# Prologue of a language-model tower: turning batch 0's first tiles on TensorE

## The edit

Batch 0's x, its second softmax and its `n` are turned by TensorE into PSUM; ScalarE takes the high half from there and VectorE the low one. Step -1 is dissolved: its work (queries and values of batch 0, the tower of batch 1, the embedding of batch 2) is written out in the prologue, with the x of batch 1 sent earlier and its convolution before `n` of batch 0 is turned. Step 0 is written out for TensorE with query tiles in the order 1, 2, 3, 0. The bias products, key row and cutting of the feed-forward weights take new places, the comparison's result goes to another buffer, and at the end of the kernel two transposes go ahead of two stores. Semaphore counts are shifted accordingly; the guards in `step` that only step -1 needed are gone.

```diff
@@ sync @@
-            spill_x(0)
-            move_x(0)
             sp.dma_start(w_out_sb[:, :, :], ...).then_inc(out_loaded, 16)
...
             turn_sel(0, 0)
...
-            turn_sel(0, 1)
             spill_x(1)
             move_x(1)
             turn_sel(1, 0)
-            for j in range(NT):
-                turn_n(0, 0, j)
...
             turn_last_n2(0)
             turn_last_n2(1)
+            turn_last_n2(2)
             store(B - 2, 0, 0)
-            turn_last_n2(2)
+            turn_last_n2(3)
             store(B - 2, 0, 1)
-            turn_last_n2(3)
@@ gpsimd @@
             gather(2)
-            sel_rest(0, 1)
             sel_rest(1, 0)
-            for j in range(NT):
-                n_rest(0, j)
@@ tensor @@
             key_query_merge(1)
+            pe.wait_ge(xe_ready, 1)
+            for c in range(NT):
+                last = nc.tensor.transpose(fr[1][:, half(c)], xe[:, c, :], ident[:, :])
+            last.then_inc(first_x_turned, 1)
             key_query_merge(2)
             pe.wait_ge(small_split, 2)
             convolution(0)
-            key_query_merge(3)
+            key_query_merge(3, (0, 1))
+            pe.wait_ge(h_x_ready, 1)
+            conv_transpose(0, 0)
+            key_query_merge(3, (2, 3))
             extension(0, 0)
-            conv_transpose(0, 0)
             pe.wait_ge(out_loaded, 48)
             value_out_merge(0)
-            ... (all five bias products)
+            pe.wait_ge(softpos_step[1], SOFTPOS_STEPS)
+            for c in range(NT):
+                last = nc.tensor.transpose(fr[1][:, half(c)], chan[1][:, c, :], ident[:, :])
+            last.then_inc(first_sel_turned, 1)
             value_out_merge(1)
             extension(0, 1)
             value_out_merge(2)
-            ... (key row product into mm[4])
             value_out_merge(3)
+            convolution(1)
+            def turn_first_n(j):
+                pe.wait_ge(n_ready, j + 1)
+                if j == 0:
+                    pe.wait_ge(merged_split, NT + 2)
+                if j == 3:
+                    pe.wait_ge(first_nt_split, 1)
+                for c in range(NT):
+                    last = nc.tensor.transpose(mm[FIRST_NT_BANK[j]][:, half(c)], n[:, j, half(c)], ident[:, :])
+                last.then_inc(first_nt_turned, 1)
+            pe.wait_ge(wide_ready, 8)
+            turn_first_n(0)
+            query_bias(0)        # 4 matmuls of one column each
+            turn_first_n(1)
+            query_bias(1)
+            turn_first_n(2)
+            query_bias(2)
+            turn_first_n(3)
+            query_bias(3)
+            ... (product for bqbk)
+            extension(1, 0)
+            conv_transpose(1, 1)
+            pe.wait_ge(merged_split, 2 * NT)
+            ... (key row product into mm[2])
             pe.wait_ge(bias_ready, 2)
             ... (attention bias product)
+            queries(0, 0, 0)
+            queries(0, 0, 1)
+            queries(0, 0, 2)
             pe.wait_ge(abs_ready, 1)
             pe.wait_ge(bias_ready, 3)
             ... (sum of the feed-forward weights' magnitudes)
+            extension(1, 1)
+            queries(0, 0, 3)
+            pe.wait_ge(q_split, 4)
+            values(0, 0, 0)
+            pe.wait_ge(tern_step, 1)
+            for j in range(1, NT):
+                values(0, 0, j)
...
-            pe.wait_ge(merged_split, 2 * NT)
-            pe.wait_ge(tern_step, 1)
-            step(-1, 1, S=False, G=False)
-            step(0, 0, G=False)
+            convolution(2)
+            scores(0, 0, 0)
+            scores(0, 0, 1)
+            extension(2, 0)
+            conv_transpose(2, 0)
+            scores(0, 0, 2)
+            scores(0, 0, 3)
+            pe.wait_ge(v_split, 4)
+            queries(1, 1, 1)
+            pe.wait_ge(prob_ready, 1)
+            queries(1, 1, 2)
+            pe.wait_ge(prob_ready, 2)
+            queries(1, 1, 3)
+            extension(2, 1)
+            pe.wait_ge(prob_ready, 4)
+            queries(1, 1, 0)
+            attend(0, 0)
+            pe.wait_ge(q_split, 8)
+            for j in range(1, NT):
+                attend(0, j)
+            for j in range(NT):
+                if j > 0:
+                    pe.wait_ge(h1_ready, j)
+                values(1, 1, j)
@@ scalar @@
+            act.wait_ge(first_x_turned, 1)
+            nc.scalar.activation(x_hi[:, PAD:], fr[1][:, :], ACT.Copy)
+            nc.scalar.activation(h[0][:, X_BLK, :], fr[1][:, :], ACT.Copy).then_inc(h_x_ready, 1)
             channel_exp(0, 0)
-            store_x(0, 0)
             sel_half(0, 0)
             store_conv(0, 0)
...
             store_ext(0, 0, 0)
+            act.wait_ge(first_sel_turned, 1)
+            nc.scalar.activation(sel_t_hi[1][...], fr[1][:, :], ACT.Copy).then_inc(first_sel_high, 1)
             merged_half(vo_hi, 0, NT)
+            store_ext(0, 0, 1)
+            store_x(1, 1)
+            channel_exp(1, 0)
+            ln1_guess(0)
             merged_half(vo_hi, 1, NT)
             for j in range(NT):
                 ln1_normalise(0, 0, j)
             merged_half(vo_hi, 2, NT)
-            for j in range(NT):
-                n_half(0, j)
             merged_half(vo_hi, 3, NT)
+            sel_half(1, 0)
+            store_conv(1, 1)
+            for j in range(NT):
+                act.wait_ge(first_nt_turned, j + 1)
+                nc.scalar.activation(nt_hi[0][:, :, half(j)], mm[FIRST_NT_BANK[j]][...], ACT.Copy
+                                     ).then_inc(first_nt_high, 1)
+            ... (step -1's exponentials, halves, queries, n of batch 1, x of batch 2, values)
@@ vector @@
+            ... (b_wide and the small weights' low halves ahead of embed(0))
             embed(0)
             channel_shift(0, 0)
+            dve.wait_ge(h_x_ready, 1)
+            nc.vector.tensor_tensor(out=x_lo[:, PAD:], in0=fr[1][:, :], in1=x_hi[:, PAD:],
+                                    op=ALU.subtract).then_inc(x_split, 1)
             channel_softmax(0, 0)
...
             ln1_finish_stats(0)
+            x_rest(1)
             ln1_scale(0)
             merged_rest(vo_lo, vo_hi, 1, NT)
             channel_softmax(1, 0)
             ... (sum of magnitudes of the feed-forward weights; merged_rest 2 and 3)
+            for j in range(NT):
+                dve.wait_ge(first_nt_high, j + 1)
+                nc.vector.tensor_tensor(out=nt_lo[0][:, :, half(j)], in0=mm[FIRST_NT_BANK[j]][...],
+                                        in1=nt_hi[0][:, :, half(j)], op=ALU.subtract).then_inc(first_nt_split, 1)
+            ... (q_bias, bqbk; embed(2), statistics and softmax 2 of batch 1, softmax 1 of batch 2)
+            for j in range(NT):
+                query_row_term(0, j)
+            for j in range(NT - 1):
+                query_rest(0, j, j)
+            ... (wscale)
+            dve.wait_ge(h_ext_ready, 4)
+            ln1_stats(1, CEXT_BLK)
+            ln1_finish_stats(1)
+            query_rest(0, NT - 1, NT - 1)
+            ln1_scale(1)
+            x_rest(2)
+            ... (comparison of the feed-forward weights)
+            value_rest(0, 0)
+            ... (ternary weights)
+            for j in range(1, NT):
+                value_rest(0, j)
```

More of the change, by code:

```diff
@@ L176, in lm_tower @@
         rows_gathered = sem("rows_gathered")
+        first_x_turned = sem("first_x_turned")
+        first_sel_turned = sem("first_sel_turned")
+        first_sel_high, first_sel_split = sem("first_sel_high"), sem("first_sel_split")
+        first_nt_turned = sem("first_nt_turned")
+        first_nt_high, first_nt_split = sem("first_nt_high"), sem("first_nt_split")
         xe_ready = sem("xe_ready")
@@ L445, in n_rest @@
             def n_rest(g, j):
-                pool.wait_ge(n_high, 4 * g + (j + 1))
-                if j == 0 and not early(g, 1):
-                    pool.wait_ge(nt_landed, 128 * g)
+                pool.wait_ge(n_high, 4 * g + (j - 3))
+                if j == 0 and not early(g, 2):
+                    pool.wait_ge(nt_landed, 128 * g - 128)
                 nc.gpsimd.tensor_tensor(out=n_lo[:, j, :], in0=n[:, j, :], in1=n_hi[:, j, :],
@@ L566, in extension @@
             def extension(g, w):
-                pe.wait_ge(sel_landed[w], 32 * g + 32)
+                if w == 1 and early(g, 1):
+                    pe.wait_ge(first_sel_split, 1)
+                else:
+                    pe.wait_ge(sel_landed[w], 32 * (g + 1 - w))
                 if w == 0:
@@ L621, in ffn, with key_query_merge @@
                 last.then_inc(f_ready, 1)
-            def key_query_merge(c):
+            def key_query_merge(c, tiles=range(NT)):
                 pe.wait_ge(qk_loaded[c], 32)
-                for j in range(NT):
+                for j in tiles:
                     last = nc.tensor.matmul(mm[j][:, :], w_qkv_sb[:, c, half(j)], w_qkv_sb[:, NT + c, :],
@@ L644, in _, with query_bias @@
             convolution(0)
-            key_query_merge(3)
+            key_query_merge(3, (0, 1))
```

(197 more changed lines are left out.)

195 lines of the change are left out of this document (89 added, 106 removed).

## The computation

```python
# B, T = 32, 512; 128 embedding channels
x = emb_table[ids] * sqrt(128) + position_table            # (B, T, 128)
x = transpose(x, (0, 2, 1))                                # (B, 128, T)
xc = causal_conv3(x, conv_w) + conv_b
def softpos(x, spos):                                      # along the 128 channels
    return concat([x, einsum('bjt,jk->bkt', softmax(x, axis=1), spos)], axis=1)
h = concat([softpos(x, spos0), softpos(xc, spos1)], axis=1)      # (B, 512, 512)

n = layernorm(h)
q, k, v = split(n @ w_qkv.T + b_qkv)
h = h + softmax(q @ k.T / sqrt(512)) @ v @ w_out.T + b_out

scale = mean(abs(w_ffn))
tern = clip(round(w_ffn / scale), -1, 1)
h = h + layernorm(h) @ (tern * scale).T + b_ffn
```

## Where the time went without the edit

| what | value |
|---|---|
| median of 3 runs | 1753.49 us (1752.01 to 1757.22) |
| profiled execution: its own time | 1757.81 us |
| profiled execution: span | 1756.0 us |
| TensorE matmul busy | 1722.2 us, 98% |
| VectorE busy | 1233.6 us, 70% |
| ScalarE busy | 912.7 us, 52% |
| GpSimd busy | 981.7 us, 56% |
| mean granted TensorE clock | 0.991 |
| chain that ended last | TensorE 88%, VectorE 4%, ScalarE 2%, issue 2%, DMA 2% |

### Profiler output for the unedited kernel

The page is one execution under the profiler, slowest core; times in us unless marked ns, Lnnn a source line. Parts: engine busy times, 40 slices in busy tenths (PEclk is TensorE's granted clock), DMA queues, the critical chain, the costliest instruction groups (busy, mean ns, idle before and its releaser), DMA issues.

```text
span 1756.0 us, 28684 instructions
## 1 busy us (share of the span) xinstructions
PE 1722.2 (98%) x7898; PEld 787.4 (45%) x7898; DVE 1233.6 (70%) x2940; ACT 912.7 (52%) x1771; POOL 981.7 (56%) x874
## 2 busy tenths in 40 slices
PE   7889999999999999999999999999999999999998
PEld 3334444444444444444444444444444444444443
DVE  4767667777677777666777766777767777766654
ACT  2346555455555545645454555545555554565533
POOL 3345656556565655555656565655656565554434
PEclk8889999999999999999999999999999999999999
DMA  6234444444444453444445344444444445444334
GB/s 195 66 67 81 113 105 111 108 107 100 100 115 105 108 119 82 108 109 111 104 114 118 73 116 105 110 105 117 91 100 114 106 110 116 87 106 103 93 76 102
DMA packets 537061, 183.17 MB, mean 104 GB/s; under 512 B 494656, under 2 KB 511552, under 8 KB 537024
## 3 DMA queue, kind: packets, MB, share of 16 engines
q1 hardware_dynamic: 532928, 174.34, 43.0%
q0 software_dynamic: 4096, 8.40, 2.1%
HBM read 23.21 MB, written 41.94 MB: 37 GB/s over the span
## 4 chain that ended last, share of the span: by engine, by line
PE 88%; DVE 4%; ACT 2%; issue 2%; DMA 2%; SPq 1%; POOL 0%; POOLq 0%; DVEq 0%; ACTq 0%
PE mm L550 23%; PE mm L551 23%; PE mm L552 23%; PE mm L618 6%; PE mm L619 6%; PE fr L560 1%; PE fr L561 1%; PE fr L562 1%; PE mm L634 1%; PE fr L574 1%; PE fr L576 1%; PE fr L575 1%; PE fr L583 1%; ACT w_sb L842 0%; DMA sel_t_lo<-sel_n_lo 0%
## 5 line engine op out<-in xcount | busy, mean ns | idle before, releaser
L463 POOL TENSOR_TENSOR n_lo<-w_sb,n_hi 128x512 f16<-128x512 f32 x128 | 148.2, 1158 | 232.5 <-ACT n_hi L849 232.3
L456 POOL TENSOR_TENSOR w_sb<-w_sb 128x512 f16<-128x512 f32 x128 | 151.7, 1185 | 197.2 <-ACT w_sb L871 197.1
L853 ACT ACTIVATE q_hi<-mm,q_bias 128x512 f16<-128x512 f32 x128 | 88.0, 687 | 251.8 <-PE mm L552 251.8
L550 PE MATMUL mm<-nt_hi,m_hi 128*128 128x512 f16 x512 | 195.9, 383 | 6.5 <-DMA nt_lo<-n_lo 3.8
L550 PE MATMUL mm<-vo_hi,nt_hi 128*128 128x512 f16 x512 | 195.3, 381 | 6.5 <-DVE q_lo L1076 6.5
L551 PE MATMUL mm<-nt_lo,m_hi 128*128 128x512 f16 x512 | 195.9, 383 | 0.0
L552 PE MATMUL mm<-nt_hi,m_lo 128*128 128x512 f16 x512 | 195.8, 382 | 0.0
L551 PE MATMUL mm<-vo_lo,nt_hi 128*128 128x512 f16 x512 | 195.2, 381 | 0.0
L552 PE MATMUL mm<-vo_hi,nt_lo 128*128 128x512 f16 x512 | 195.1, 381 | 0.0
L550 PE MATMUL mm<-v_hi,pt_hi 128*128 128x512 f16 x512 | 194.1, 379 | 0.8 <-DMA pt_lo<-w_sb 0.8
L550 PE MATMUL mm<-nt_hi,q_hi 128*128 128x512 f16 x512 | 194.0, 379 | 0.0
(11 more groups left out here) (133 smaller groups left out, 3390.8 us busy)
## 6 DMA issues: line engine op xcount, KB each, us to landing
out_h<-res SPq DMA_DIRECT2D x64, 256.0 KB, 2.7
out_h<-w_sb SPq DMA_DIRECT2D x64, 256.0 KB, 2.6
x_turn<-x_blk SPq DMA_DIRECT2D x32, 256.0 KB, 2.2
x_t<-x_turn SPq DMA_DIRECT2D x128, 64.0 KB, 2.7
w_sb<-in_w_qkv SPq DMA_DIRECT2D x8, 256.0 KB, 4.6
gathered_sb<-in_emb,idx POOLq DMA_INDIRECT x128
nt_hi<-n_hi SPq DMA_TRANSPOSE x128, 2.3
nt_lo<-n_lo SPq DMA_TRANSPOSE x128, 2.3
```

The lines of the kernel that those rows point to most:

```text
L456: nc.gpsimd.tensor_tensor(out=p_lo[:, j, :], in0=prob[:, j, :], in1=p_hi[:, j, :], op=ALU.subtract).then_inc(p_split, 1)
L463: nc.gpsimd.tensor_tensor(out=n2_lo[:, j, :], in0=n2[:, j, :], in1=n2_hi[:, j, :], op=ALU.subtract).then_inc(n2_split, 1)
L550: nc.tensor.matmul(dst[:, :], a_hi(c), b_hi(c), start=(c == 0), stop=False)
L853: nc.scalar.activation(q_hi[:, j, :], mm[QUERY_BANK[j]][:, :], ACT.Identity, bias=q_bias[:, j:j + 1]).then_inc(q_high, 1)
```

## Timing with the edit

Faster: a run takes 1.2% less time than it did.

The changed kernel took 1733.2 us (median; 1732.5 to 1735.1) beside 1753.4 us before it: a ratio of 0.9879, with a 95% interval from 0.9861 to 0.9897, so 21 us less, give or take 3. The profiled spans are 1732.8 and 1756.0 us, 23.2 us apart.

What follows compares the result with a forecast made beforehand. TensorE, busy for 98% of the span, was taken to bound the kernel, leaving only prologue losses to win. Idle 15.6 + clock 9 - transposes 3.6 = 21.0 us, from 1753.5 to 1732.5 us, range 1724 to 1745.

Steps and rivals of the forecast that it cites:

- Batch 0's x turned on TensorE, 6.6 us of wait to be won with some clock: Prologue: TensorE's 6.6 us wait for batch 0's low half of x, nearly all expected back.
- n, 3.8 us of wait that turning it on TensorE would remove: Prologue: TensorE's 3.8 us wait for the last transposed piece of n, nearly all expected back.
- which takes the round trips through DMA out of the first waits: Prologue: claimed effect of turning batch 0's x, second softmax and n on TensorE; waits of 6.6 and 3.8 us.
- The 6.5 us ahead of the values, of which about 2 would stay because VectorE is busy: Prologue: wait for VectorE's last query split; about 2 us stay, as splits, row terms and batch 1's normalisation remain.
- New waits of 2 us in the prologue (value weights, ScalarE's store of batch 1's x): Prologue: perhaps 2 us lost to the value weights and the store now ahead of batch 0's normalisation.
- The clock, 9 us: First three waits' stretches: 9 us won of the 10.2 us of clock lost, as one-column bias products remain.
- the transposes, 3.6 us: Added TensorE work: six groups of four transposes, 0.6 us each, 3.6 us in all.
- the three waits: Prologue waits for x, n and last query split: clock averages 0.83, 3.4 us per 20 us stretch, 10.2 in all.
- Step 0, the 2.7 us that its new order would gain: Step 0: three query tiles fill TensorE's wait for the last softmax exponential; all 2.7 us expected back.

## Afterwards

### Why the prediction was right, and where its terms were wrong

**The total.** 1732.5 us were forecast and 1733.2 measured, inside the range of 1724 to 1745. By spans, 21.0 us were forecast and 23.2 measured. That closeness is partly luck: for the prologue (all that TensorE does before step 0, the first step that makes scores) the prediction's terms come to 18.3 us, and it gained 25; for step 0 it counted on 2.7 us, and it lost 4.3; the last 20 us, which the prediction left out, gained 2.2.

**The main cause of the measured outcome** is that TensorE reaches step 0 at 80.8 us instead of 105.8, 25 us earlier, and it has two parts of unlike size. The new order of the work alone brings 15 us of this: with x, the second softmax and n all turned by DMA again but the order kept, step 0 starts at 90.7 us and the kernel takes 0.9930 of the time before. It took away the wait for n (3.8 us), most of the one for the last query split (6.5 us, 1.6 left) and 6.7 us of low clock. With that order in place, the early x brings 8.6 us: with x alone sent through DMA again, the first queries start at 66.1 us instead of 57.6, and the ratio rises from 0.9879 to 0.9927.

**Batch 0's x turned on TensorE, 6.6 us of wait to be won with some clock: right.** The wait came back as 7.6 us when x went by DMA, with the low clock behind it, 8.6 us in all.

**n, 3.8 us of wait that turning it on TensorE would remove: right in size, wrong in cause.** The wait is gone, but with n turned by DMA it stays away: the first queries start at 57.44 us with the DMA and 57.55 without, and the kernel takes 0.9876 of the time before against 0.9879. The new order puts 15.6 us of other TensorE work between n and the queries (bias products, key row, attention bias, batch 1's first extension), and the last DMA transpose of n lands 1.2 us before the queries need it. So the step that failed is "which takes the round trips through DMA out of the first waits" as the source of these 3.8 us: that reason holds for x only.

**The 6.5 us ahead of the values, of which about 2 would stay because VectorE is busy: the size was right (1.6 us stay), the reason wrong.** What held the split was its place in VectorE's queue and not the amount of work. The last query split stood behind an operation of 128x4 elements (the first of the scaling of batch 1's normalisation) that took 5.22 us, from 86.04 to 91.26 us, while GpSimd made four additions from 86.32 to 91.23 us. The changed kernel calls the split ahead of that operation. This swap alone, in the kernel before, starts the values at 88.0 us instead of 92.6 and takes 0.9973 of the time. With GpSimd's additions moved instead, the operation takes 0.16 us. The Trainium skill, page "SBUF — State Buffer", section "SBUF: two separate sides", says that VectorE and GpSimd share one pair of SBUF ports by an exclusive lock, that whichever starts first has it for its whole instruction, and that a VectorE operation with two SBUF inputs needs it against a GpSimd operation that reads SBUF. The trace agrees that the operation is blocked, with 5.22 us beside GpSimd and 0.16 us without it. It differs in the extent: the operation stood still through four GpSimd instructions and not one, and by the profile, whose times for GpSimd are rough, it had started 0.28 us before the first of them.

**New waits of 2 us in the prologue (value weights, ScalarE's store of batch 1's x): they did not come.** TensorE waits 4.7 us for its first weights, where it waited 5.1 before, and 1.6 us for the split, nothing else before step 0. In all, 17.4 us of idle time went there (23.7 to 6.3), where 12.9 had been counted. The prediction left out two small waits of 0.8 and 0.9 us as well.

**The clock, 9 us, and the transposes, 3.6 us.** TensorE's time outside waits up to step 0 fell from 82.0 to 74.5 us, for the same matmuls and 24 transposes more. The transposes add 2.6 us from start to start (six groups of 0.43), not 3.6: the page's lengths overlap the next instruction. So the clock gave about 10.1 us (7.5 + 2.6), near the 9 forecast, but two errors cancel in that. Behind each of the three waits the low clock cost about 2.6 us of work and not 3.4, since part of it passed while TensorE stood still: behind the last query split, for example, 15 products took 5.85 us (92.57 to 98.42) and would have taken 3.2 at the spacing of 0.22 us. And the prediction counted nothing for 40 to 60 us, where TensorE never waited and the granted clock was 0.83 too, behind the one-column bias products; with the change it was 0.91 there, and 2 us came from that stretch.

**Step 0, the 2.7 us that its new order would gain: wrong.** The wait for the fourth exponential is gone, and one of 6.4 us for batch 2's transposed softmax stands in its place, with 0.83 of the clock around it. With the old order put back, TensorE waits 6.2 us for that exponential and starts the attention at 114.2 us, against 114.1. The prediction took the old wait as it was and left out what the change puts on VectorE ahead of the scores. Before, VectorE made the ternary feed-forward weights at 64.3 to 68.5 us, long before step 0, and its first maximum of the scores came 4.7 us behind the start of step 0, with a wait for TensorE. The change puts these two passes (4.5 us) at 80.6 to 85.6 us, into the start of step 0; VectorE works without a gap up to that maximum, which now comes 8.3 us behind the start. That is 3.6 of the 4.3 us that go back here; the other 0.7 are lost between it and the attention. An early arrival of TensorE is not the cause: with x by DMA again TensorE reaches step 0 8.6 us later, with all three tiles by DMA 9.9 us later, and it waits the same 6.4 us both times. And in the kernel before with the query split moved up it arrives 5.7 us earlier and waits 2.7 us as before. That the weights' place is the cause is read from these traces; no kernel with the weights moved alone was run.

**The end, not in the prediction.** The prologue was not the only place to win: in the page before, TensorE stands at eight tenths in the last of the 40 slices too. It waits 2.0 us there for a DMA transpose ahead of its last products. The change puts two transposes ahead of two stores in the queue, the wait is gone, and with the old order restored 1.3 us of it came back.

**What stays open.** The second softmax was not undone alone; it and n share the 1.3 us that x and the order leave. The three turns in the old order of the work were not run either, so the 3.8 us for n may well be won by turning it on TensorE where no other work covers the DMA. Moving the ternary weights out of the start of step 0, into the 6.1 us in which VectorE stands idle just ahead of 79.25 us, was not tried; by the rows it could win up to about 3.6 us (an estimate, 8.3 - 4.7).

### What to carry to other kernels

A wait in a prologue can be removed by making its source faster or by putting other ready work in front of it. Here the second did most, and made one of the faster sources (n) superfluous, so test each part alone before keeping it. When work is moved out of the way of one wait, look at what it now stands ahead of: 4.5 us on VectorE cost nothing where they were, and cost 3.6 us at the start of step 0. Measure such a chain from the start of its step and not from zero, or a longer chain looks like an engine that comes too early. And look for short operations with long times in front of a critical call: a 128x4 operation of 5.22 us, which takes 0.16 us undisturbed, is a stall, and calling the critical one first cost nothing.

### What the runs showed of the hardware

- A VectorE operation with two SBUF inputs can stand still through several GpSimd instructions in a row, not only the one that is running: 5.22 us behind four additions of 1.2 us each, and 0.16 us without them. In the run with the swap, the query split, which reads one input from PSUM, ran at its usual 0.75 us (87.20 to 87.95) inside GpSimd's additions (87.03 to 91.94). An operation with two SBUF inputs can also get in between: with the change, batch 2's low half of x ran from 79.25 to 80.63 us inside GpSimd's four low halves of n (76.69 to 81.64).
- Transposes set between one-column products can cost nothing. With n turned by DMA, the 40 bias products stood alone: the granted clock was 1.00 in their first 2.0 us, 0.75 in the next 2.0 and 0.50 from 45.76 to 48.70 us, although TensorE never waited, and the last eight of them took 1.71 us. With 16 transposes between them the granted clock stayed at 1.00 up to 47.91 us, and those eight took 0.89 us. Both kernels start the work behind batch 1's extension at the same time (48.70 and 48.71 us), so 1.8 us of transposes cost nothing.
